# Attention weights split once per group of four heads and kept in SBUF, instead of in every job

## The diff under test

The head weights get four buffers each instead of two. GpSimd splits the 11 pieces once per group, in the same order, each as soon as the last job of the group before has projected with it; then it adds to the three counters what the group's other seven jobs wait for. SyncE loads raw weights once per group, after the group's first two jobs. TensorE takes the weights from buffer `i` instead of `i % 2`; ScalarE's and VectorE's programs are unchanged.

```diff
-        uq = [[mem.sb(f"uq{i}_{s}", [P, QCC, HD], F32R) for s in HI_LO] for i in range(2)]
-        uk = [[mem.sb(f"uk{i}_{s}", [P, KVCC, HD], F32R) for s in HI_LO] for i in range(2)]
+        uq = [[mem.sb(f"uq{i}_{s}", [P, QCC, HD], F32R) for s in HI_LO] for i in range(GH)]
+        uk = [[mem.sb(f"uk{i}_{s}", [P, KVCC, HD], F32R) for s in HI_LO] for i in range(GH)]
...
-                for h in range(GH):
-                    if h == 1 and not last:
-                        sp.wait_ge(head_w, (j + 1) * 2 * GH)
-                        load_raw(after)
-                    store(j * GH + h, h % 2)
...
+            for g in range(GROUPS):
+                last = g == GROUPS - 1
+                for odd in range(2):
+                    job(g * B + odd, odd, True)
+                if not last:
+                    sp.wait_ge(head_w, (g * B + 1) * 2 * GH)
+                    load_raw(g + 1)
+                with sp.Fori(g * B // 2 + 1, (g + 1) * B // 2 - last) as jj:
+                    for odd in range(2):
+                        job(jj * 2 + odd, odd, True)
...
-            def split(parts, raw, waits, done, j):
...
+            def split(parts, raw, free, done, j):
+
+                splits[0] += 1
+                if j:
+                    pool.wait_ge(proj_ok, j * PER_JOB + AT[free] + 1)
                 pool.tensor_copy(parts[0], raw).then_inc(raw_hi, 1)
-                pool.wait_ge(raw_hi, j * PIECES + k + 1)
-                return pool.tensor_tensor(parts[1], raw, parts[0].bitcast(F32), ALU.subtract).then_inc(done, 1)
+                pool.wait_ge(raw_hi, splits[0])
+                pool.tensor_tensor(parts[1], raw, parts[0].bitcast(F32), ALU.subtract).then_inc(done, 1)
...
+                split_head(3)
+                for done, parts in ((head_w, 2 * GH), (pair_w, PAIRS), (job_w, 1)):
+                    pool.wait_ge(done, j * parts + parts)
+                    pool.sem_inc(done, (B - 1) * parts)
+
+            for g in range(GROUPS):
+                split_group(g)
...
-                    w, x_, chunks = [a[:] for a in uq[i % 2]], qc[odd], QCC
+                    w, x_, chunks = [a[:] for a in uq[i]], qc[odd], QCC
...
-                    w, x_, chunks = [a[:] for a in uk[i % 2]], kvc[odd], KVCC
+                    w, x_, chunks = [a[:] for a in uk[i]], kvc[odd], KVCC
```

More of the change, by code:

```diff
@@ L571, in _, with job @@
             sp.sem_inc(o_free, 2)
-            def job(j, odd, last):
-                if not last:
-                    after = sp.snap((j + 1) // B)
+            def job(j, odd, more):
                 for h in range(GH):
-                    if h == 1 and not last:
-                        sp.wait_ge(head_w, (j + 1) * 2 * GH)
-                        load_raw(after)
                     store(j * GH + h, h % 2)
-                if not isinstance(j, int):
-                    ahead = sp.snap((j + 2) % B)
+                if more:
+                    ahead = sp.snap((j + 2) % B) if not isinstance(j, int) else (j + 2) % B
                     sp.wait_ge(s_done, j * GH * LT + GH * LT + SB)
@@ L585, in job @@
                     load_keys(ahead, odd)
-            trips(sp, job)
+            for g in range(GROUPS):
[8 more added lines that the diff above has]
+                        job(jj * 2 + odd, odd, True)
+            for odd in range(2):
+                job(JOBS - 2 + odd, odd, False)
             store(JOBS * GH, 0)
@@ L598, in _ @@
             splits = [0]
-            def split(parts, raw, waits, done, j):
[L602 to L606, removed]
-                pool.tensor_copy(parts[0], raw).then_inc(raw_hi, 1)
-                pool.wait_ge(raw_hi, j * PIECES + k + 1)
-                return pool.tensor_tensor(parts[1], raw, parts[0].bitcast(F32), ALU.subtract).then_inc(done, 1)
@@ L611, in job @@
-            def job(j, odd, last):
-                def used(u, jobs):
-                    return (proj_ok, j * PER_JOB + AT[u] + 1 + (1 - jobs) * PER_JOB)
+            def split(parts, raw, free, done, j):
+                splits[0] += 1
+                if j:
+                    pool.wait_ge(proj_ok, j * PER_JOB + AT[free] + 1)
+                pool.tensor_copy(parts[0], raw).then_inc(raw_hi, 1)
+                pool.wait_ge(raw_hi, splits[0])
+                pool.tensor_tensor(parts[1], raw, parts[0].bitcast(F32), ALU.subtract).then_inc(done, 1)
@@ L615, in split_head, with split_group @@
+            def split_group(g):
+                j = g * B
                 def split_head(h):
                     cols = slice(h * HD, (h + 1) * HD)
-                    free = used(("KN", h + 2), 1) if h < 2 else used(("KN", h - 2), 0)
-                    split([w[:] for w in uq[h % 2]], uq_raw[:, :, cols], [free], head_w, j)
-                    split([w[:] for w in uk[h % 2]], uk_raw[:, :, cols], [], head_w, j)
+                    split([w[:] for w in uq[h]], uq_raw[:, :, cols], ("QN", h), head_w, j)
+                    split([w[:] for w in uk[h]], uk_raw[:, :, cols], ("KN", h), head_w, j)
@@ L621, in split_pair @@
                 def split_pair(k):
-                    split([w[:] for w in wqr[k]], qr_raw[:, :, k * 2 * R:(k + 1) * 2 * R], [used(("QR", k), 1)], pair_w, j)
-                pool.wait_ge(raw_in, j * RAW_IN + RAW_IN)
-                pool.sem_inc(carry, 1)
+                    split([w[:] for w in wqr[k]], qr_raw[:, :, k * 2 * R:(k + 1) * 2 * R], ("QR", k), pair_w, j)
+                pool.wait_ge(raw_in, (g + 1) * RAW_IN)
                 split_pair(0)
                 split_head(0)
-                split([w[:] for w in uv], uv_raw[:], [used(("V", LT - 1), 1)], job_w, j)
+                split([w[:] for w in uv], uv_raw[:], ("V", LT - 1), job_w, j)
@@ L632, in job @@
                 split_head(3)
-            trips(pool, job)
+                for done, parts in ((head_w, 2 * GH), (pair_w, PAIRS), (job_w, 1)):
[3 more added lines that the diff above has]
+                split_group(g)
         @block.tensor
```

## The program it belongs to

```python
kv_c = kv @ W_kvc                                   # 256 wide
q_c = layernorm(x) @ W_dq                           # 384 wide
q_nope, q_rope = q_c @ W_uq, rope(q_c @ W_qr)       # per head 128 and 64
k_nope, v = kv_c @ W_uk, kv_c @ W_uv                # per head 128 and 128
k_rope = rope(kv_c @ W_kr)                          # shared by the heads
scores = (q_nope @ k_nope.T + q_rope @ k_rope.T) / sqrt(192)
attn = softmax(where(mask, scores, -1e30))
x = x + concat_heads(attn @ v) @ W_o
x = x + experts(layernorm(x))                       # 32 experts, top 8
```

## Baseline

| | before |
|---|---|
| median of 3 runs | 6931.76 us (6922.52 to 6933.94) |
| the profiled execution's own time | 6933.41 us |
| span of the profile | 6931.8 us |
| TensorE busy in the span | 6599.4 us (95%) |
| VectorE, ScalarE, GpSimd busy in the span | 3746.5, 2568.4, 2816.6 us |
| 426 to 2412 us: TensorE, VectorE, ScalarE, GpSimd busy | 1904.6, 1551.6, 1185.3, 613.8 of 1986 us |
| granted TensorE clock in 426 to 2412 us | 1.00 |

### Profiler output for the unedited kernel

One profiled execution on the slowest core, in us unless ns is written; L12 is line 12 of the kernel. 1 busy time (PEld: TensorE's weight loads), 2 busy tenths in 40 slices (PEclk: granted clock), 3 DMA queues, 4 the chain that ended last, 5 costly groups with the idle time before them and its releaser, 6 DMA issues.

```text
span 6931.8 us, 126389 instructions
## 1 busy us (share of the span) xinstructions
PE 6599.4 (95%) x33628; PEld 5828.1 (84%) x33629; DVE 3746.5 (54%) x6630; ACT 2568.4 (37%) x4490; POOL 2816.6 (41%) x2655
## 2 busy tenths in 40 slices
PE   4989999999999989998899999999999999999998
PEld 4867777777777778887799999999999999999998
DVE  7658777877787744444444444443444444444442
ACT  2345565656565532222222332232223323332221
POOL 8123323332233213333454444454445454544453
PEclk8999999999999999999899999999999999999999
DMA  3652333233323243332554554454455555554543
GB/s 139 209 198 97 119 119 106 97 119 118 109 96 119 85 143 107 107 108 77 135 135 106 133 133 106 107 136 107 107 135 133 120 123 124 139 136 109 117 110 72
DMA packets 563974, 831.25 MB, mean 120 GB/s; under 512 B 218816, under 2 KB 364865, under 8 KB 563778
## 3 DMA queue, kind: packets, MB, share of 16 engines
q1 hardware_dynamic: 292962, 537.33, 22.8%
q0 software_dynamic: 110016, 292.17, 19.9%
q10 hardware_dynamic: 160928, 0.91, 1.3%
HBM read 589.49 MB, written 250.09 MB: 121 GB/s over the span
## 4 chain that ended last, share of the span: by engine, by line
PE 44%; DMA 2%; DVE 2%; issue 2%; ACTq 1%; ACT 1%; DVEq 1%; SPq 0%; POOL 0%; POOLq 0%
PE d_gate L60 5%; PE d_gate L62 5%; PE d_gate L61 5%; PE d_up L60 5%; PE d_up L61 5%; PE d_up L62 5%; PE d_yps L60 5%; PE d_yps L62 5%; PE d_yps L61 5%; DMA d_raw<-in_L_ffn_down_proj 2%; PE d_hturn L1554 1%; ACT d_w_hi L1469 1%; DVE d_w_lo L67 1%; DVE d_xT_lo L67 1%; ACTq L1378 1%
## 5 line engine op out<-in xcount | busy, mean ns | idle before, releaser
L1429 POOL DMA_INDIRECT d_x<-x1n,d_rows x1088 | 1124.2, 1033 | 357.2 <-issue 318.1
L1439 POOL DMA_INDIRECT out_rows<-d_y,d_slots x272 | 466.4, 1715 | 1494.9 <-issue 863.4
L60 PE MATMUL d_gate<-d_w_hi,d_xT_hi 128*128 x2176 | 764.7, 351 | 68.4 <-DVE d_xT_lo L67 66.2
L61 PE MATMUL d_gate<-d_w_lo,d_xT_hi 128*128 x2176 | 741.1, 341 | 0.0
L62 PE MATMUL d_gate<-d_w_hi,d_xT_lo 128*128 x2176 | 741.1, 341 | 0.0
L61 PE MATMUL d_up<-d_w_lo,d_xT_hi 128*128 x2176 | 737.5, 339 | 0.0
L60 PE MATMUL d_up<-d_w_hi,d_xT_hi 128*128 x2176 | 737.5, 339 | 0.0
L62 PE MATMUL d_up<-d_w_hi,d_xT_lo 128*128 x2176 | 737.5, 339 | 0.0
L1485 ACT ACTIVATE d_xT_hi<-d_turned 128x512 fp32r<-128x512 f32 x544 | 313.8, 624 | 939.0 <-PE d_up L62 506.8
L60 PE MATMUL d_yps<-d_w_hi,d_hT_hi 128*128 x1632 | 647.0, 396 | 1.6 <-DVE d_hT_lo L67 1.6
L62 PE MATMUL d_yps<-d_w_hi,d_hT_lo 128*128 x1632 | 645.0, 395 | 0.0
(11 more groups left out here) (242 smaller groups left out, 16231.2 us busy)
## 6 DMA issues: line engine op xcount, KB each, us to landing
d_raw<-in_L_ffn_gate_proj SPq DMA_DIRECT2D x62, 768.0 KB, 5.1
d_raw<-in_L_ffn_up_proj SPq DMA_DIRECT2D x62, 768.0 KB, 5.0
d_raw<-in_L_ffn_down_proj SPq DMA_DIRECT2D x62, 768.0 KB, 6.6
outT<-b_out SPq DMA_DIRECT2D x129, 256.0 KB, 2.0
c_raw<-outT SPq DMA_DIRECT2D x128, 256.0 KB, 5.0
b_uq_raw<-in_L_xattn_W_uq SPq DMA_DIRECT2D x32, 768.0 KB, 4.5
b_qc_hi<-qcT_hi SPq DMA_DIRECT2D x32, 768.0 KB, 4.3
b_qc_lo<-qcT_lo SPq DMA_DIRECT2D x32, 768.0 KB, 5.8
```

What stands on the lines that cost most here:

```text
L60: pe.matmul(out, lhsT_hi, rhs_hi, start=start, stop=False)
L61: pe.matmul(out, lhsT_hi, rhs_lo, start=False, stop=False)
L1429: pool.indirect_dma_start(xg[i % 2][:, n, :], None, x1n.rearrange("t (a d) -> (t a) d", a=QUARTERS), bass.IndirectOffsetOnAxis(rows[i][:, ...
L1439: pool.indirect_dma_start(out, bass.IndirectOffsetOnAxis(slots[i][:, 0:1].bitcast(U32), 0), y[i % 2][:], None, compute_op=ALU.add).then_in ...
```

## A guess before measuring

TensorE was taken to bound the attention stage, waiting for the keys' low part from VectorE. Waits of 29 x 2 x 1.15 = 66.7 us, taken as 65, off 6931.8 gave about 6867 us, range 6853 to 6885.

## On the chip

Faster: a run takes 0.95% less time than it did.

| | before | after |
|---|---|---|
| median of 4 runs | 6932.85 us (6922.52 to 6939.38) | 6864.24 us (6857.65 to 6871.74) |
| ratio, 95% interval | | 0.9905 (0.9890 to 0.9919) |
| span of the profile | 6931.8 us | 6856.0 us |
| VectorE, GpSimd busy | 3746.5, 2816.6 us | 3584.7, 2271.3 us |
| read from HBM | 589.49 MB | 527.10 MB |

The kernel is 68.6 us faster by the medians (predicted: about 65). The profiled run of the changed kernel is the fastest of its four (6857.65 us), so the 75.8 us between the spans say a little too much. The gain lies in the attention stage. The view of one tile's instructions shows it by the first and last matmul of the output projection, which follows attention: before, then after (durations min/median/max in ns, then first and last start in us).

The account below looks back on a forecast made before the run.

Parts of the forecast that it names:

- The main cause: Attention stage: GpSimd's splits slow VectorE, so TensorE waits for the keys' low part, 77.2 us in 62 places.
- The size of one wait: Before the next head's scores: 1.15 us, of which normalisation gives 0.56 and the two rotary low parts 0.50 us.
- The number of waits: Attention jobs: 29 of 32 run with GpSimd idle, two waits of 1.15 us saved in each, 66.7 us; ceiling 77.2.
- The turn of a group: Jobs 7, 15 and 23, where GpSimd still splits: their waits stay; nothing added, as the split has most of a job.
- The reloads: Raw weight loads that fall away: not on TensorE's path.
- The way to no gain: Steady-state attention: VectorE's chain still ends after TensorE's, waits shrink only a little or return at another tile; about 6925 us.

Follow-up runs that it names:

- changed, extra splits: Changed kernel, with GpSimd also doing eleven split-sized pieces in each group's seven other jobs, into tiles nothing reads; 6927.32 us, ratio 1.0010 to the kernel before.
- changed, extra memsets: Changed kernel with the same extra pieces, each made of three memsets of about the same total time that only write SBUF; 6878.14 us, ratio 0.9931.

## Afterwards

### Why the prediction was right

Predicted were 6867 us (6853 to 6885); measured 6864.24, a ratio of 0.9905 (0.9890 to 0.9919).

**The main cause.** GpSimd's splits of the weights, done again in every job, held up VectorE, and in two of the four steps of a job VectorE's chain of work ended after TensorE's, so TensorE waited for the low part of the next keys: 77.2 us in 62 places before, 8.0 us in 7 places after. When GpSimd did extra pieces of the same size at the same moments in the changed kernel, into tiles that nothing reads, while the four buffers and the single load per group stayed, the wait came back (77.9 us in 60 places) and the time with it (6927.32 us, ratio 1.001 to the kernel before). That is the measurement which shows it.

**The size of one wait.** The prediction took 1.15 us for a wait and accounted for 1.06 of it by two VectorE operations, the normalisation of a probability tile and the low parts of the rotary queries, compared with a step of the kernel before in which a late reload had left GpSimd idle. This held. What the critical operations add, from single steps of four kernels; the last column is the time from the start of the matmul ahead to the start of the scores' first:

| kernel | two normalisations + rotary pair | over the changed kernel | TensorE's marked wait | start to start |
|---|---|---|---|---|
| changed (GpSimd idle) | 0.49 + 0.49 + 1.41 us | 0 | 0 | 0.46 us |
| before | 0.53 + 1.05 + 1.91 us | 1.10 us | 1.15 us | 1.54 us |
| changed, extra splits | 0.60 + 1.05 + 1.94 us | 1.20 us | 1.28 us | 1.67 us |
| changed, extra memsets | 0.64 + 0.67 + 1.41 us | 0.33 us | 0.40 us | 0.79 us |

By the starts the kernels lose 1.08, 1.21 and 0.33 us against the changed one, which is the excess of the chain within 0.02: the step has no slack, so what VectorE loses there is lost to TensorE. Back-to-back matmuls start 0.23 us apart, so even in the changed kernel, with 0.46, the low part of the keys comes some 0.2 us late.

**The number of waits.** The prediction counted 29 undisturbed jobs with two waits of 1.15 us, 66.7 us, and took 65 off the time without a reason for the difference. The first job has no such wait beside its long first one, and the last job has one: outside the three jobs in which GpSimd still splits, the kernel before has 55 of them, of 1.20 us in the mean, 66.1 us together. So the count was three too high and the size 0.05 us too small, and the two errors all but cancel. The stage became 65.1 us shorter; that this is just the rounded 65 is luck. The other 3.5 us of the 68.6 between the medians are less than the spread of single executions (6857.65 to 6871.74 us), and no run explains them.

**The turn of a group: a step that missed, by little.** The prediction left the old waits in the three jobs in which GpSimd splits the next group's weights, 6.9 us in six places, and added nothing. In fact these waits fell to half (8.0 - 4.6 = 3.4 us in six places), and another came: TensorE waits about 1.5 us, once in each of these jobs, for the low part of the turned probabilities (4.4 us in all). Together 7.8 us stand where 6.9 were left; that the sum hardly suffers is luck. A likely source of the new wait is the split of the values' weights, which now lies in another step of the job. The changed kernel around 886 us, in order of time:

```profile
885.82 2.39 POOL L613 TENSOR_TENSOR b_uv_lo<-b_uv_raw,b_uv_hi 128x1024 fp32r<-128x1024 f32 x1
...
886.09 2.40 DVE L843 TENSOR_SCALAR b_probs<-b_probs,b_rinv 128x512 f32<-128x512 f32 x1
```

The normalisation of 0.49 us takes 2.40 us and ends 0.28 us after GpSimd's subtraction. That this is what makes the wait at 898 us later in the same job was not tried.

**The reloads.** The loads of raw weights that fall away (62 MB) were said not to be on TensorE's path, and they are not: the kernel before with one load per group took 6920.60 us against 6920.59 us as it was, and the changed kernel with a load in every job kept the ratio of 0.9905.

**The way to no gain** that was named had two parts. That VectorE's chain still ends after TensorE's in the steady state is so, by some 0.2 us (0.46 against 0.23 us above). That the waits would therefore shrink only a little is not: at these places 1.54 us from start to start became 0.46.

**How GpSimd holds VectorE up.** With GpSimd doing as much work (617.4 us in the stage), but writing only, the operation with two inputs in SBUF stayed at 692 ns and the one with a single input in SBUF rose from 504 to 613 ns; with real splits they took 928 and 796. The Trainium skill, page "SBUF — State Buffer", section "Who interferes with whom", states just this pair of rules: a VectorE instruction with two SBUF inputs contends with a GpSimd instruction that reads SBUF and not with one that only writes, and one in a 2-port mode, which `tensor_scalar` can enter, contends with GpSimd in general. The durations agree with both rules; that this normalisation ran in such a mode no run here shows. The same section has the later one wait until the earlier is done. The traces agree: in the kernel before 204 normalisations took over 0.56 us, and every one of them ended 0.28 to 0.29 us after the end of a GpSimd instruction, as the one of 2.40 us above did.

### What to carry to other kernels

Work on an engine that is idle most of the time is not free when it holds up an engine on the critical chain: compare the duration of the same instruction with the neighbour busy and with the neighbour idle. A rare stretch of the kernel itself in which the neighbour happens to be idle is the cheapest forecast there is. Where the work can't be dropped, move it: eleven extra pieces per job, released ahead of the late result, ended attention 67.7 us later than in the changed kernel (2477.6 against 2409.9 us), and released in the steps without rotary work only 3.8 us later (2413.7 us); some 2 us of each are of the kernel's start. VectorE's hold-up in the normalisation also shrank with the move, from 148 to 52 us, and those 52 us cost TensorE no wait in 29 of 32 jobs.

### What the runs showed of the hardware

GpSimd is held up too. In the kernel before, a subtraction for a head's key weights took 1.06 us while VectorE made rotary low parts, and another 0.74 us away from them; in the timeline of that kernel:

```profile
1040.17 1.06 POOL L609 TENSOR_TENSOR b_uk_lo<-b_uk_raw,b_uk_hi 128x256 fp32r<-128x256 f32 x1
...
1082.63 0.74 POOL L609 TENSOR_TENSOR b_uk_lo<-b_uk_raw,b_uk_hi 128x256 fp32r<-128x256 f32 x1
```

And the hold-up follows the length of the neighbour's single instruction, not only its total time: beside memsets of 0.55 to 0.82 us a normalisation took 0.64 to 0.82 us, beside subtractions of about 1.08 us it took 1.05, and beside one of 2.39 us it took 2.40. In the kernel with memsets, too, all 276 normalisations of over 0.56 us ended 0.28 to 0.29 us after the end of a GpSimd instruction. A held-up normalisation shows no idle time and no releaser in the profile; the end of the neighbour's instruction is what gives it away.
